# Cross-attention layer and recurrent layer in one kernel: inputs of the recurrence reloaded at their stores, kept-back stages mixed earlier, first quad and three scan units of the next group moved into the "pre" stage

### Which function is being tuned?

```python
# layer 0
attn = softmax(q @ k.T * scale)                  # 16 heads of 32
h = h + (attn @ v) @ cproj_w + cproj_b
h = h + gelu(ln(h) @ fc_w + fc_b) @ proj_w + proj_b
# layer 1
xa = ln(h); sx = shift(xa) - xa
xxx = tanh((xa + sx * maa_x) @ maa_w1) @ maa_w2  # five low-rank parts
xk, xw, xv, xr, xg = xa + sx * (maa_stack + xxx)
w = exp(-exp(time_decay + tanh(xw @ td_w1) @ td_w2))
r, k, v, g = xr @ Wr.T, xk @ Wk.T, xv @ Wv.T, silu(xg @ Wg.T)
for t in range(112):                             # per head, state s is 16x16
    a = outer(k[t], v[t])
    out[t] = r[t] @ (u * a + s)
    s = a + w[t][:, None] * s
x1 = h + (group_norm(out) * g) @ Wo.T
xc = ln(x1); sx2 = shift(xc) - xc
rr = sigmoid((xc + sx2 * ffn_maa_r) @ Wfr.T)
kk = relu((xc + sx2 * ffn_maa_k) @ Wfk.T) ** 2
y = x1 + rr * (kk @ Wfv.T)
```

### Which lines change?

The arithmetic stays the same in kind and amount. What moves:

- VB (v in the scan's layout) is loaded by SyncE as soon as v is stored; the state's start `s0` and the first two blocks of k, decay and r by GpSimd inside "pre", in separate transfers, with semaphores of their own for s0 and r. The product u·r·k (`bon`) moves from the first unit to the one with r.
- The next attention's first scores (TensorE), masks (VectorE) and exponentials (ScalarE) and the scan's first three units stand ahead of or beside P4; the attention's 16 steps then hold 45 units instead of 48.
- In the last "pre", statistics of kept-back stages 0 and 1 stand behind the second mix, their columns ahead of P2 and P3, and their mixes behind those for P3 and P4. Their mixes use two buffers in turn; stage 0's key product moves behind P4, and AHEAD has another order, so that `fr` and `fv` of stage 2 follow the last sum.
- In the groups after the first, ScalarE takes the group norm's square root (`group_std`) two gelus before the end of the MLP instead of after it.
- The last scan's four state buffers are taken in another order.

```diff
@@ -49,18 +46,22 @@
 LAST = [2, 0, 1, 3]
 
 
+
 UNITS = 5
-UNITS_A_STEP = 3
-IN_STEPS = GB * HQ * UNITS_A_STEP
+STEPS = GB * HQ
+IN_MIXES, IN_STEPS = 3, 48
 
 BLOCK = 2
+
+
+def upto(t):
+    return IN_MIXES + (t + 1) * (IN_STEPS - IN_MIXES) // STEPS
 
 
 def pieces_of(g):
     if g == NG:
-        return [(kind, k) for k in range(NG) for kind in (["wo"] if k == NG - 1 else []) + ["fk", "fr", "fv"]
-                if (kind, k) != ("fk", 0)]
-    return MLP_P + ([("wo", 0)] if g > 0 else []) + PRE_P[0:2] + ([("fk", 0)] if g == NG - 1 else []) + PRE_P[2:4]
+        return [(kind, k) for k in range(NG) for kind in (["wo"] if k == NG - 1 else []) + ["fk", "fr", "fv"]]
+    return MLP_P + ([("wo", 0)] if g > 0 else []) + PRE_P
 
 
 PIECES = [(g, piece) for g in range(NG + 1) for piece in pieces_of(g)]
@@ -68,12 +69,14 @@
 
 
 
-AHEAD = {0: [("fr", 0, 0), ("fr", 0, 1), ("fr", 0, 2), ("fr", 0, 3)], 1: [("fv", 0, 0), ("fv", 0, 1)],
-         2: [("fv", 0, 2), ("fv", 0, 3), ("ln", 1)], 4: [("fk", 1, 0), ("fk", 1, 1)], 5: [("fk", 1, 2), ("fk", 1, 3)],
-         6: [("fr", 1, 0), ("fr", 1, 1)], 7: [("fr", 1, 2), ("fr", 1, 3)], 8: [("fv", 1, 0), ("fv", 1, 1), ("ln", 2)],
-         9: [("fv", 1, 2), ("fv", 1, 3)], 10: [("fk", 2, 0), ("fk", 2, 1)], 11: [("fk", 2, 2), ("fk", 2, 3)],
-         12: [("fr", 2, 0), ("fr", 2, 1)], 13: [("fr", 2, 2), ("fr", 2, 3)],
-         RS: [("fv", 2, 0), ("fv", 2, 1), ("fv", 2, 2), ("fv", 2, 3)]}
+AHEAD = {0: [("fk", 0, 0), ("fk", 0, 1)], 1: [("fk", 0, 2), ("fk", 0, 3)],
+         2: [("fr", 0, 0), ("fr", 0, 1)], 3: [("fr", 0, 2), ("fr", 0, 3)],
+         4: [("fv", 0, 0), ("fv", 0, 1)], 5: [("fv", 0, 2), ("fv", 0, 3)],
+         6: [("fk", 1, 0), ("fk", 1, 1)], 7: [("fk", 1, 2), ("fk", 1, 3)],
+         8: [("fr", 1, 0), ("fr", 1, 1)], 9: [("fr", 1, 2), ("fr", 1, 3)],
+         10: [("ln", 2), ("fv", 1, 0), ("fv", 1, 1)], 11: [("fv", 1, 2), ("fv", 1, 3)],
+         12: [("fk", 2, 0), ("fk", 2, 1)], 13: [("fk", 2, 2), ("fk", 2, 3)],
+         RS: [(kind, 2, at) for kind in ("fr", "fv") for at in range(4)]}
 
 
 class Chain:
...
@@ -188,9 +191,9 @@
 
         XF = Wk[:, :, :].rearrange("p e n -> p (e n)")[:, 0:E * GB * (LQ + 1)].rearrange(
             "p (e b t) -> p e b t", e=E, b=GB)
-        SF = Wv[:, :, :].rearrange("p e n -> p (e n)")[:, 0:E * T].rearrange("p (e b t) -> p e b t", e=E, b=GB)
-        CK = Wq[:, :, :].rearrange("p e n -> p (e n)")[:, 0:E * T].rearrange("p (e t) -> p e t", e=E)
-        CR = Wc[:, :, :].rearrange("p e n -> p (e n)")[:, 0:E * T].rearrange("p (e t) -> p e t", e=E)
+        SF = [w[:, :, :].rearrange("p e n -> p (e n)")[:, 0:E * T].rearrange("p (e t) -> p e t", e=E) for w in (Wv, Wc)]
+        CK = [Wq[:, :, :].rearrange("p e n -> p (e n)")[:, 0:E * T].rearrange("p (e t) -> p e t", e=E),
+              YB[:, :, :].rearrange("p j t -> p (j t)").rearrange("p (e t) -> p e t", e=E)]
         KK = qT
         RR = [ctx_t[0:LQ, :, :, :].rearrange("p s e t -> p (s e t)")[:, k * D:(k + 1) * D] for k in range(GB)]
         xf = [V[0:LQ, :, :, :].rearrange("p s c n -> p (s c) n")[:, k, :] for k in range(GB)]
@@ -199,9 +202,8 @@
         XAc = XA[:, :, :, :].rearrange("p e b t -> p (e b) t")
         wrep = XA[:, :, :, :].rearrange("p e b t -> p (e b t)")[:, 0:2 * JH * LQ].rearrange(
             "p (s n) -> p s n", s=2)
-        S_of = [C[1][:, :, :].rearrange("p e (b t) -> p (e b) t", b=GB),
-                C[0][:, :, :].rearrange("p e (b t) -> p (e b) t", b=GB), SX,
-                HT[:, :, :].rearrange("p e (b t) -> p (e b) t", b=GB)]
+        S_mid = C[1][:, :, :].rearrange("p e (b t) -> p (e b) t", b=GB)
+        S_last = [SX, S_mid, *(t[:, :, :].rearrange("p e (b t) -> p (e b) t", b=GB) for t in (C[0], HT))]
 
         bank = [ctxm.enter_context(nc.psum_tensor(f"bank{k}", [P, 512], F32)) for k in range(8)]
         PT_BANK, O_BANK = 6, 7
...
@@ -572,14 +575,14 @@
                 for j in range(1, 5):
                     if 2 < j + 1 < 5:
                         low_rank(j + 1)
+                    if g == NG - 1 and j in (2, 3):
+                        last_cols(j - 2)
+                    if g < NG - 1 and j == 4:
+                        scores((g + 1) * GB, 0)
                     w = weights(g, PRE_P[j - 1])
                     pe.wait_ge(mix_ready, g * 9 + j + 5)
                     channels_out([("P", g, j, e) for e in range(E)], w, C[j % 2])
                     piece_done(g, PRE_P[j - 1])
-                    if g == NG - 1 and j == 1:
-                        last_cols(0)
-                    elif g == NG - 1 and j == 2:
-                        last_stage(g, [("fk", 0, e) for e in range(E)])
 
             def sum_channels(p):
                 for k in SC:
@@ -590,7 +593,7 @@
                     for k in range(E):
                         last_ = nc.tensor.matmul(
                             bank[SC[k]][:, 0:T], ident[:, :],
-                            S_of[i % 4][:, GB * k:GB * (k + 1), :].rearrange("p j t -> p (j t)"),
+                            S_last[i % 4][:, GB * k:GB * (k + 1), :].rearrange("p j t -> p (j t)"),
                             start=(i == 0), stop=(i == RS - 1))
                         if i == RS - 1:
                             closed(last_, ("Y", p, k), SC[k])
@@ -623,7 +626,8 @@
                 query(0, e)
             for g in range(NG + 1):
                 if g < NG:
-                    scores(g * GB, 0)
+                    if g == 0:
+                        scores(0, 0)
                     for b in range(GB):
                         for e in range(E):
                             step(g * GB + b, e)
@@ -697,15 +701,9 @@
             piece(0)
             piece(1)
             for g in range(NG + 1):
-                if g > 0:
-                    p = g - 1
+                if 0 < g < NG:
                     for e in range(E):
                         sp.wait_ge(e_out[e], 64 * g)
-                    sp.dma_start(VB[:, :, :].rearrange("p j t -> p (j t)"), v_d[p * P:(p + 1) * P, :]).then_inc(v_in, 16)
-                    for b in range(GB):
-                        sp.dma_start(s0[RH * b:RH * (b + 1), :, :].rearrange("p i j -> p (i j)"),
-                                     ctx[p * GB + b, 2:2 + RS, :].rearrange("s (q c) -> (s q) c", c=RS * RS)
-                                     ).then_inc(v_in, 16)
                 if g < NG:
                     for b in range(GB):
                         n = g * GB + b
...
@@ -739,6 +737,11 @@
                         at += 1
                         if g > 0 and PIECES[at - 1][1] == ("wo", 0):
                             y_columns(g)
+                        elif PIECES[at - 1] == (g, ("g", 0)):
+                            for e in range(E):
+                                sp.wait_ge(e_out[e], 64 * g + 48)
+                            sp.dma_start(VB[:, :, :].rearrange("p j t -> p (j t)"), v_d[g * P:(g + 1) * P, :]
+                                         ).then_inc(v_in, 16)
             sp.wait_ge(out_done, 16 * (B - GB))
 
         @block.gpsimd
...
                 to = rkw[:, k % 2, :, :, :]
                 pool.dma_start(to[:, :, 0:2, :].rearrange("p q s t -> p q (s t)"),
                                rows[:, :, 0:2, :].rearrange("p q s t -> p q (s t)")).then_inc(rkw_in[k % 2], 16)
                 pool.dma_start(to[:, :, 2, 1:LQ], rows[:, :, 2, 0:LQ - 1]).then_inc(rkw_in[k % 2], 16)
+
+            def load_first(p, which, done):
+
+                for k in range(2):
+                    rows = rkw_d[p * P:(p + 1) * P, k * BLOCK:(k + 1) * BLOCK, :, :]
+                    if which == 2:
+                        pool.dma_start(rkw[:, k, :, 2, 1:LQ], rows[:, :, 2, 0:LQ - 1]).then_inc(done[k], 16)
+                    else:
+                        pool.dma_start(rkw[:, k, :, which, :], rows[:, :, which, :]).then_inc(done[k], 16)
 
             def blocks_after(p, lo, hi):
                 for k in range(2, RS // BLOCK):
@@ -827,11 +839,6 @@
 
             for g in range(NG + 1):
                 p = g - 1
-                if g > 0:
-                    for e in range(E):
-                        pool.wait_ge(e_out[e], 64 * g)
-                    load_block(p, 0)
-                    load_block(p, 1)
                 if g < NG:
                     for b in range(GB):
                         n = g * GB + b
@@ -847,18 +854,21 @@
                                     inv_std("ln1", n + GB + 1)
                             if g > 0:
                                 t = b * HQ + e
-                                blocks_after(p, t * UNITS_A_STEP, (t + 1) * UNITS_A_STEP)
+                                blocks_after(p, upto(t - 1), upto(t))
                     inv_std("ln2", g * GB + GB)
                     if g > 0:
                         blocks_after(p, IN_STEPS, RS * UNITS)
                 else:
                     for i in range(RS):
-                        if i in (1, 7):
-                            last_std(1 if i == 1 else 2)
```

(179 more changed lines are left out.)

20 lines of the change are left out of this document (11 added, 9 removed).

### Where does the old version spend its time?

The page is one execution under the profiler, slowest core; times in us unless marked ns, Lnnn a source line. Parts: engine busy times, 40 slices in busy tenths (PEclk is TensorE's granted clock), DMA queues, the critical chain, the costliest instruction groups (busy, mean ns, idle before and its releaser), DMA issues.

```text
span 1914.3 us, 18207 instructions
## 1 busy us (share of the span) xinstructions
PE 1748.8 (91%) x6760; PEld 874.4 (46%) x6760; DVE 1166.4 (61%) x1621; ACT 646.8 (34%) x1494; POOL 271.3 (14%) x353
## 2 busy tenths in 40 slices
PE   6999999899999998999999989899699889798948
PEld 3555544345555443455554434455344334343423
DVE  1233100427998956259989653599795631998942
ACT  2565301216664112156641112566311132222111
POOL 1001000112120001222110012121100021632020
PEclk9999999799999998899999999999699889898979
DMA  7010022133110331331102333310123124212131
GB/s 247 2 54 22 1 88 68 44 119 105 54 33 12 95 117 51 111 123 45 53 11 77 97 93 109 120 42 8 34 88 111 45 74 149 78 56 69 51 102 41
DMA packets 75270, 138.82 MB, mean 73 GB/s; under 512 B 16496, under 2 KB 27248, under 8 KB 75184
## 3 DMA queue, kind: packets, MB, share of 16 engines
q1 hardware_dynamic: 60832, 102.89, 17.0%
q0 software_dynamic: 11136, 31.17, 5.5%
q10 hardware_dynamic: 3216, 3.60, 0.6%
HBM read 113.78 MB, written 23.86 MB: 72 GB/s over the span
## 4 chain that ended last, share of the span: by engine, by line
PE 68%; DVE 21%; issue 3%; ACT 3%; DMA 2%; ACTq 1%; POOL 1%; SPq 1%; DVEq 0%; POOLq 0%
PE bank L312 46%; PE bank L471 11%; DVE C L1220 4%; DVE sm L1161 3%; PE bank L556 3%; PE bank L591 2%; PE bank L354 2%; DVE C L1210 2%; DVE YB L1232 2%; DVE C L1224 2%; DMA s<-in_ctx 1%; PE bank L346 1%; PE bank L366 1%; PE bank L570 1%; ACT XA L920 1%
## 5 line engine op out<-in xcount | busy, mean ns | idle before, releaser
L1161 DVE CUSTOM_DVE_ANT_0 sm<-bank,maskb 112x375 f32<-112x375 f32 x256 | 124.0, 541 | 166.6 <-PE bank L346 166.6
L1220 DVE TENSOR_TENSOR_SCAN C<-XA,C 128x896 f32<-128x896 f32 x112 | 222.7, 2022 | 0.0
L471 PE MATMUL bank<-ring,HT 128*112 128x512 f32 x512 | 222.3, 592 | 0.0
L312 PE MATMUL bank<-C,ring 128*128 128x448 f32 x512 | 207.3, 567 | 6.1 <-DVE C L1390 6.1
L312 PE MATMUL bank<-ctx_t,Wk 128*128 128x375 f32 x512 | 195.9, 508 | 13.2 <-DMA Wk<-in_wk 11.1
L312 PE MATMUL bank<-SX,ring 128*128 128x448 f32 x512 | 198.5, 547 | 7.8 <-ACT SX L920 7.8
L312 PE MATMUL bank<-Wv,ctx_t 128*125 128x512 f32 x384 | 182.3, 600 | 0.4 <-ACT C L920 0.4
L354 PEld LDWEIGHTS bank<-ident,sm 112*125 112x125 f32 x768 | 125.2, 194 | 118.9 <-ACT sm L935 55.2
L941 ACT ACTIVATE probT<-bank 125x336 f32<-125x336 f32 x256 | 114.0, 445 | 149.2 <-PE bank L354 147.5
L935 ACT ACTIVATE sm<-sm,nm 112x375 f32<-112x375 f32 x256 | 153.5, 600 | 12.5 <-DVE nm L1161 12.0
L312 PEld LDWEIGHTS bank<-C,ring 128*128 128x128 f32 x512 | 101.4, 201 | 113.5 <-issue 113.5
(11 more groups left out here) (154 smaller groups left out, 2152.5 us busy)
## 6 DMA issues: line engine op xcount, KB each, us to landing
ring<-in_stream SPq DMA_DIRECT2D x64, 1024.0 KB, 5.3
ctx_t<-in_ctxT SPq DMA_DIRECT2D x16, 750.0 KB, 4.8
rkw_scratch<-HT POOLq DMA_DIRECT2D x48, 224.0 KB, 3.0
rkw<-rkw_scratch POOLq DMA_DIRECT2D x32, 224.0 KB, 3.1
HT<-in_x SPq DMA_DIRECT2D x16, 224.0 KB, 5.3
X<-in_x SPq DMA_DIRECT2D x16, 224.0 KB, 6.1
v_scratch<-HT POOLq DMA_DIRECT2D x16, 224.0 KB, 2.7
VB<-v_scratch SPq DMA_DIRECT2D x4, 896.0 KB, 7.1
```

Source lines behind the costliest of these rows:

```text
L312: last_ = nc.tensor.matmul(out_ap, pairs[k][0], pairs[k][1], start=(k == 0), stop=(k == len(pairs) - 1))
L471: last_ = nc.tensor.matmul(bank[SC[b]][0:LQ, :], HT[:, c, b * LQ:(b + 1) * LQ], w[:, c, :], start=(m == 0 and c == 0), stop=(m == 3 and c ...
L1161: nc.vector.tensor_tensor_reduce(out=sm[0:LQ, slot, :], in0=tile(name)[0:LQ, 0:LK], in1=maskb[:, n % 2, :], scale=-SCALE, scalar=3.0e38, o ...
L1220: own.step(nc.vector.tensor_tensor_scan(out=part, data0=wrep[:, i % 2, :], data1=part, initial=0.0, op0=ALU.mult, op1=ALU.add))
```

### How fast was the old version?

| | us |
|---|---|
| median of 3 runs | 1905.12 (1903.7 to 1909.99) |
| profiled execution, own time | 1916.2 |
| its span in the trace | 1914.3 |
| TensorE busy | 1748.8 (91%) |
| VectorE busy | 1166.4 (61%) |
| ScalarE busy | 646.8 (34%) |
| GpSimd busy | 271.3 (14%) |
| mean granted TensorE clock | 0.94 |

### Did it help?

New time over old: 0.9729, so faster.

The kernel after the change takes 1859.35 us (median of 4 runs, 1850.46 to 1861.14), against 1907.55 us (median of 4 runs) for the kernel before: ratio 0.9729, 95% interval 0.9676 to 0.9781. That is 48 us, or 2.7%. The forecast was 1832 us, from 1812 to 1860: the time lies 0.65 us inside the end of that range (one of the four runs, 1861.14 us, outside it), and a third of the gain that was forecast is missing.

What follows compares the result with a forecast made beforehand. It took VectorE to bound the attentions beside a scan, and TensorE, closely followed by VectorE, the last scan. Savings of 20 + 11 + 45 = 76 us gave 1829, taken as 1832 us since overlaps won't all hold; range 1812 to 1860.

Steps and rivals of the forecast that it cites:

- three terms: The forecast's savings: 20 us in the attentions, 11 us by the earlier square root, 45 us in the tail.
- The attentions: Second to fourth attention, filled by VectorE: moving some 8 us of its work out saves 4, 4 and 12 us.
- The square root two gelus sooner: At three borders after the MLP, TensorE stands still about 5 us; the earlier root saves 11 us in all.
- The last "pre": A 6.1 us wait for a mix goes and a key product moves; the gate product ends near 1597, not 1618.8 us.
- The tail: Last scan starts near 1585 us, its last sum at 1758 instead of 1803.6; group norm hidden but for 1 us: 45 saved.
- the fixed interleaving: In the last scan: its losses move the last sum from near 1755 us, by TensorE's work, to 1758.
- The way to the other side: Inputs landing well after the gate product starve TensorE about 7 us at three borders: 1925 us; chance of slower 0.05.

### Why was the prediction right, and which of its steps failed?

The change moved work within each engine's fixed order and loaded the recurrence's inputs earlier; the kernel went from 1907.55 to 1859.35 us, where 1832 had been forecast. **The main cause of the gain** is that the inputs now land before the gate product (P4) ends and that the scan of the last group and the first mixes of the kept-back feed-forward run beside the last projections instead of behind them. Without the early quad and units, late loads gave a ratio of 0.9858 and early loads 0.9721. With the inputs loaded late and all else as changed, the kernel took 1915.8 us and nothing was gained (ratio 1.0004), since the early units then also held up the next attention. With the kept-back stages arranged as before and the early loads kept it took 1884.59 us; with that arrangement alone, loads late, 1890.74 us. Each half is worth about 1.5%, and together they make the 2.7%. That the forecast's range held, by 0.65 us, is partly luck: one of its three terms came to nothing, and the others came out near their size in part for other reasons than it gave.

**The attentions: right in their sum, not in its parts, and less sure in time.** The forecast took 20 us from the three attentions with a scan, because VectorE filled them; in the traces they are 6.9, 7.3 and 5.7 us shorter, 19.9 in all, but spread evenly and not 4, 4 and 12, so the sum agrees by luck, and 2.5 us of it are scores that only moved ahead of P4. The fourth kept more idle time than was thought: TensorE still has only 139.8 us of work in 161.1. With quad and units put back into the attention, but the early loads kept, the three grew by 12.6 us and yet the kernel took 1856.65 us, the same. TensorE then ran at a mean granted clock of 0.953 instead of 0.949, and each of three products behind the third attention took 12.22 us where it took 13.7. So of the 20 us that the stages show, the early loads hold 7, and the 13 of quad and units were not seen in the total, where its four runs lie 13 us apart. Why the clock was granted higher is not settled, nor whether it would be so on other chips.

**The square root two gelus sooner, 11 us: the step that failed.** The forecast said that each border after an MLP would lose most of TensorE's 5 us of standing still before the recurrence's output product. With the root put back behind the MLP the kernel took 1857.46 us, no longer than with it. At the last border the rows are normalised at 1451.3 us and the MLP ends at 1465.8 us, 14 us for a chain (store, reload, gate) that took 13 before. But SyncE issues a weight piece of 1 MB at 1452.4 us and the store right behind it, at 1452.5: the store takes 8.4 us instead of 3.6, the chain 19, and TensorE waits 4.7 us, much as before. With the store issued ahead of the piece the three waits vanish and the kernel takes 1836.95 us. The step was also priced too low: the product right behind each wait took 9.10, 9.20 and 10.15 us at a granted clock of 0.78, 0.77 and 0.70, and without the waits 6.87 us at 1.00, so that the waits of 14.3 us cost 22 in all. That the time then comes near the 1832 us of the forecast is chance. The forecast read which engine released the wait, and not what stood ahead in the queue at the new time. The Trainium skill, in "DMA: Bandwidth & Descriptors", section "Queues, rings and completion order", says that each DMA engine takes the descriptors of one issuing engine's row in ring order; the trace agrees, 8.4 us being close to the medians of a piece (5.2) and a store (3.6) one behind the other.

**The last "pre": right.** P4 was to end 21.8 us earlier; counted from the start of the first projection (P1) it ended 21.1 us earlier, with or without the early loads (62.06 and 61.99 us). The wait of 6.1 us for a mix is gone, and 12.2 us are the moved product. TensorE's other waits in this stage shrank by 2.5 us, and the small rest is what the granted clock gave and took: the product behind that wait took 14.6 us at 0.84 and now 12.1 at 1.00, while the first one took 1.5 us longer.

**The tail: 45 us forecast, 40.6 found.** The last sum started 41.0 us earlier, counted from P1, where 46 were forecast, and the end behind it grew by 0.4 us where 1 was. The scan's first product now starts 13.3 us ahead of P4's end, much as forecast (about 12). What was mis-sized is the loss by the fixed interleaving, taken as 3 us: VectorE was busy for 152.3 of 164.9 us, and TensorE stood still for 20.9 us (144.0 of 164.9 busy). 9.5 us of that were the keys of kept-back stage 0 (`qT`), whose evictions ScalarE has behind a decay that waits for the scan's fourth round, and 11.3 us the normalised rows of stage 2. The first 7.0 of these were again ScalarE's order, a decay ahead of the rows; in the other 4.3 ScalarE itself waited 3.3 us for the last of GpSimd's column statistics. But TensorE also had less work than the forecast's 158 us in this stretch, 144.0: stage 2's `fr` and stage 1's columns had moved out of it and stage 0's keys in, and the granted clock was 0.93 instead of 0.90. So the last sum came only 4.6 us later than forecast. A kernel with those steps sooner wasn't run, so what they would bring is open.

**The clock and the sum.** The stages' gains add up to 60.9 us, 2.5 of them moved elsewhere, and the medians differ by 48.2. The same stage of two kernels, with the same work in it, varies by some 9 us between profiled executions, with the clock at which TensorE's products run.

**The way to the other side** that the forecast named, inputs landing late with the units ahead of the masks, is what the kernel with late loads shows: TensorE waits up to 14.3 us at an attention's start instead of 7, and the kernel takes 1915.8 us, where 1925 had been named. In the changed kernel it didn't come about: in the first group the scan's first product, which needs v, starts at 420.5 us, and P4 ends at 430.7.

### What carries over to other kernels?

When engines run in fixed order, an item put early on one engine is worth only what its inputs' arrival allows: time the loads first, then move the work, as the 1915.8 us of the late loads show. When a result comes earlier, look up what its own queue will be carrying at the new time; one DMA of 1 MB issued just ahead cost as much as the earlier result had won. A wait of TensorE can cost more than its own length, as the products behind the three waits show. And a saving of a few microseconds in a stage bound by one engine may not show in the total while TensorE's granted clock moves by half a per cent.

### What did the runs show of the hardware?

Tiny GpSimd operations beside long VectorE ones took up to nine times their usual time. GpSimd and then VectorE in the changed kernel's last scan (start us, us):

```profile
1687.65 0.22 POOL L763 TENSOR_SCALAR vare_post<-mv_post 112x1 f32<-112x1 f32 x1
1687.95 2.31 POOL L766 TENSOR_TENSOR rstd_post<-vare_post,half 112x1 f32<-112x1 f32 x1
1690.36 1.69 POOL L774 TENSOR_SCALAR shift<-mv_post,rstd_post 112x1 f32<-112x1 f32 x1
1692.13 1.93 POOL L763 TENSOR_SCALAR vare_post<-mv_post 112x1 f32<-112x1 f32 x1
```

```profile
1687.85 1.99 DVE L1259 TENSOR_TENSOR SX<-VB,rkw 128x1776 f32<-128x1776 f32 x1
1689.75 0.17 DVE L1262 COPY SX<-s 128x16 f32<-128x16 f32 x1
1689.96 4.08 DVE L1267 TENSOR_TENSOR_SCAN SX<-XA,SX 128x896 f32<-128x896 f32 x2
```

The first `vare_post` takes 0.22 us. The next, at 1692.13 us, takes 1.93 and ends at 1694.06 us, with the second scan (1689.96 + 4.08 = 1694.04); the `shift` ahead of it ends about where the first of the two scans does (1692.05, about 1692.0). The same kind of `rstd_post` took 0.57 us at 1686.64. So one column of statistics waited for whole VectorE instructions, and ScalarE waited 3.3 us for the last column of this chain. The Trainium skill, in "SBUF — State Buffer", section "SBUF: two separate sides", says of the port pair that the two engines share that it is "an exclusive lock, not a bandwidth split"; the rows agree.

Time and mean granted clock went together in the runs of one kernel: thirteen runs of the kernel before went from 1904.07 us at 0.947 to 1929.73 at 0.933. What lowered the clock in the longer ones stays open. Where the wait ahead of a product was gone, its granted clock rose from 0.70 to 1.00 and its time fell from 10.15 to 6.87 us.
